# Eight-expert layer: the high and low parts of the next weights made piece by piece on VectorE, with two raw buffers

### What does this kernel compute?

```python
xg = xpad[buf]
h = jax.nn.gelu(jnp.einsum('ecd,edh->ech', xg, W1) + b1[:, None, :], approximate=False)
out = jnp.einsum('ech,ehd->ecd', h, W2) + b2[:, None, :]
w = rw_pad[buf, jnp.arange(E, dtype=jnp.int32)[:, None]]
weighted = out * w[..., None]
final = jnp.zeros((N + 1, C), xf.dtype).at[buf.reshape(-1)].add(weighted.reshape(-1, C))
```

### Which lines change?

The raw weights get a second buffer, so the raw weights of even and of odd experts lie apart, and a load waits for the preparation two experts back. In each of an expert's eight steps VectorE copies an eighth of the next weights' high parts (128x512), and subtracts for the low part of the eighth before; the eighth low part follows the last step, ahead of the next rows' low part. GpSimd no longer works on weights here; the very first expert's weights are prepared as before, ahead of the stage. The second even expert's raw weights are loaded at the start of the stage.

```diff
@@ -250,8 +250,8 @@
         s_full, s_done = signal("s_full", NA), signal("s_done", NA)
         psS = bank[0:3]
 
-        w_loaded = signal("w_loaded", 2, 32)
-        w_high, w_split = signal("w_high", 2), signal("w_split", 2)
+        w_loaded = [signal(f"w_loaded{i}", 1, 32) for i in range(2)]
+        first_high, w_split = sem("first_high"), signal("w_split", 2)
 
         def load_stacks(sp, b, g):
 
@@ -282,23 +282,11 @@
                                      1.0, LOWEST, ALU.add, ALU.max,
                                      top_score[g % 2][:, t, hd:hd + 1]).then_inc(s_done.sem, 1)
 
-        def load_weights(sp, pair, i):
+        def load_weights(sp, pair, i, w1_raw, w2_raw):
             sp.dma_start(w1_raw, w1.rearrange("e (c p) n -> e p c n", p=P)[pair * 2 + i]
-                         ).then_inc(w_loaded.sem, 16)
+                         ).then_inc(w_loaded[i].sem, 16)
             sp.dma_start(w2_raw, w2.rearrange("e (k p) n -> e p k n", p=P)[pair * 2 + i]
-                         ).then_inc(w_loaded.sem, 16)
-
-        def high_weights(dve, pair, i, w1_part, w2_part):
-            dve.wait_ge(w_loaded.sem, w_loaded.at(pair, i))
-            dve.tensor_copy(w1_part[0], w1_raw)
-            dve.tensor_copy(w2_part[0], w2_raw).then_inc(w_high.sem, 1)
-
-        def low_weights_1(pool, pair, i, w1_part):
-            pool.wait_ge(w_high.sem, w_high.at(pair, i))
-            pool.tensor_tensor(w1_part[1], w1_raw, w1_part[0], ALU.subtract)
-
-        def low_weights_2(pool, w2_part):
-            pool.tensor_tensor(w2_part[1], w2_raw, w2_part[0], ALU.subtract).then_inc(w_split.sem, 1)
+                         ).then_inc(w_loaded[i].sem, 16)
 
 
         with ExitStack() as embedding:
...
@@ -827,7 +815,7 @@
                 rounds2(sp, body)
 
                 sp.wait_ge(w_split.sem, w_split.at(0, 0))
-                load_weights(sp, 0, 1)
+                load_weights(sp, 0, 1, w1_raw, w2_raw)
                 for stored in h_stored:
                     sp.wait_ge(stored.sem, stored.at(NB - 1, 0))
 
...
@@ -1076,7 +1064,9 @@
                         elif what == "weights" and n == 0:
 
                             dve.wait_ge(p_full.sem, p_full.at(NB - 1, 2 * NU - 1))
-                            high_weights(dve, 0, 0, w1_first, w2_first)
+                            dve.wait_ge(w_loaded[0].sem, w_loaded[0].at(0, 0))
+                            dve.tensor_copy(w1_first[0], w1_raw)
+                            dve.tensor_copy(w2_first[0], w2_raw).then_inc(first_high, 1)
                         elif what == "heads":
                             dve.wait_ge(heads_turned.sem, heads_turned.at(b, n))
                             o = psM[:, :].rearrange("p (t h d) -> p t h d", t=NT, h=GH)
@@ -1147,9 +1137,11 @@
                                                ALU.subtract).then_inc(m_split.sem, 1)
                         elif what == "weights":
                             if n == 0:
-                                low_weights_1(pool, 0, 0, w1_first)
+                                pool.wait_ge(first_high, 1)
+                                pool.tensor_tensor(w1_first[1], w1_raw, w1_first[0], ALU.subtract)
                             else:
-                                low_weights_2(pool, w2_first)
+                                pool.tensor_tensor(w2_first[1], w2_raw, w2_first[0],
+                                                   ALU.subtract).then_inc(w_split.sem, 1)
                         elif what == "stats":
                             pool.wait_ge(moments_ready.sem, moments_ready.at(b, n))
                             pool.sem_inc(idle, 1)
@@ -1185,6 +1177,8 @@
         NP = E // 2
         w1_part = [w1_first, [t[:, :, :] for t in two("w1_part", [P, CH, HID], F32R)]]
         w2_part = [w2_first, [t[:, :, :] for t in two("w2_part", [P, KH, C], F32R)]]
+        w1_raws = [sb("w1_raw_even", [P, CH, HID], F32)[:, :, :], w1_raw]
+        w2_raws = [sb("w2_raw_even", [P, KH, C], F32)[:, :, :], w2_raw]
         b2_all = two("b2_all", [P, C], F32)
         taken = two("taken", [P, NS, ROW], F32)
         takenT = [two(f"takenT{i}_", [P, CH, CAP], F32R) for i in range(2)]
...
@@ -1231,9 +1226,9 @@
 
                 def next_weights(pair, i):
 
-                    sp.wait_ge(w_split.sem, w_split.at(pair, i - 1))
+                    sp.wait_ge(w_split.sem, w_split.at(pair, i - 2))
                     sp.sem_inc(idle, 1)
-                    load_weights(sp, pair, i)
+                    load_weights(sp, pair, i, w1_raws[i], w2_raws[i])
 
                 def load_rows(pair, i):
 
@@ -1247,11 +1242,15 @@
                                  ).then_inc(b2_loaded[i].sem, 16)
 
                 load_rows(0, 0)
-                with sp.Fori(0, NP - 1) as pair:
+                load_weights(sp, 1, 0, w1_raws[0], w2_raws[0])
+                with sp.Fori(0, NP - 2) as pair:
                     load_rows(pair, 1)
-                    next_weights(pair + 1, 0)
+                    next_weights(pair + 1, 1)
                     load_rows(pair + 1, 0)
-                    next_weights(pair + 1, 1)
+                    next_weights(pair + 2, 0)
+                load_rows(NP - 2, 1)
+                next_weights(NP - 1, 1)
+                load_rows(NP - 1, 0)
                 load_rows(NP - 1, 1)
 
             @block.tensor
...
@@ -1377,14 +1377,37 @@
                         dve.tensor_scalar(given[i][:, s, :], given[i][:, s, :], gate[i][:, s:s + 1], None,
                                           ALU.mult).then_inc(g_ready.sem, 1)
 
+                def piece(w1_at, w2_at, k):
+
+                    if k < KH // 2:
+                        return w1_at[:, k // 2, k % 2 * CAP:(k % 2 + 1) * CAP]
+                    at = 2 * (k - KH // 2)
+                    return w2_at[:, at:at + 2, :]
+
+                def high_piece(i, k):
+                    dve.tensor_copy(piece(w1_part[i][0], w2_part[i][0], k),
+                                    piece(w1_raws[i], w2_raws[i], k)).then_inc(w_high.sem, 1)
+
+                def low_piece(pair, i, k):
+                    dve.wait_ge(w_high.sem, w_high.at(pair, KH * i + k))
+                    last = dve.tensor_tensor(piece(w1_part[i][1], w2_part[i][1], k), piece(w1_raws[i], w2_raws[i], k),
+                                             piece(w1_part[i][0], w2_part[i][0], k), ALU.subtract)
+                    if k == KH - 1:
+                        last.then_inc(w_split.sem, 1)
+
                 def run_expert(pair, i, next_pair):
                     for k in range(KH):
                         low_hidden(pair, i, k)
-                        if k == 1 and next_pair is not None:
-
-                            dve.wait_ge(g_full.sem, g_full.at(pair, NS * i - 1))
-                            high_weights(dve, next_pair, 1 - i, w1_part[1 - i], w2_part[1 - i])
+                        if next_pair is not None:
+                            if k == 0:
+
+                                dve.wait_ge(g_full.sem, g_full.at(pair, NS * i - 1))
+                                dve.wait_ge(w_loaded[1 - i].sem, w_loaded[1 - i].at(next_pair, 0))
+                            high_piece(1 - i, k)
+                            if k:
+                                low_piece(next_pair, 1 - i, k - 1)
                     if next_pair is not None:
+                        low_piece(next_pair, 1 - i, KH - 1)
                         rows_and_gates(next_pair, 1 - i)
                     give(pair, i)
 
@@ -1397,12 +1420,7 @@
 
             @block.gpsimd
             def _(pool):
-                def prepare(pair, i):
-                    low_weights_1(pool, pair, i, w1_part[i])
-                    low_weights_2(pool, w2_part[i])
-
-                def run_expert(pair, i, prepare_next):
-                    prepare_next()
+                def run_expert(pair, i):
                     for s in range(NS):
                         pool.wait_ge(g_ready.sem, g_ready.at(pair, NS * i + s))
                         pool.sem_inc(idle, 1)
@@ -1417,11 +1435,9 @@
                             in_=given[i][:, s, :], in_offset=None, bounds_check=N + CAP - 1, oob_is_err=True,
                             compute_op=ALU.add).then_inc(scattered, 16)
 
-                with pool.Fori(0, NP - 1) as pair:
-                    run_expert(pair, 0, lambda: prepare(pair, 1))
-                    run_expert(pair, 1, lambda: prepare(pair + 1, 0))
-                run_expert(NP - 1, 0, lambda: prepare(NP - 1, 1))
-                run_expert(NP - 1, 1, lambda: None)
+                with pool.Fori(0, NP) as pair:
+                    run_expert(pair, 0)
+                    run_expert(pair, 1)
                 pool.wait_ge(scattered, added(NP - 1, 1))
 
 
```

More of the change, by code:

```diff
@@ L801, in _ @@
             def _(sp):
-                for s in [m_loaded, *h_stored, w_loaded]:
+                for s in [m_loaded, *h_stored, *w_loaded]:
                     sp.sem_inc(s.sem, s.credit)
-                load_weights(sp, 0, 0)
```

(7 more changed lines are left out.)

### What does the profiler show before the change?

One profiled execution on the slowest core, in us unless ns is written; L12 is line 12 of the kernel. 1 busy time (PEld: TensorE's weight loads), 2 busy tenths in 40 slices (PEclk: granted clock), 3 DMA queues, 4 the chain that ended last, 5 costly groups with the idle time before them and its releaser, 6 DMA issues. The chain is left out here.

```text
span 742.4 us, 12283 instructions
## 1 busy us (share of the span) xinstructions
PE 605.5 (82%) x3613; PEld 433.0 (58%) x3613; DVE 411.1 (55%) x1042; ACT 317.1 (43%) x564; POOL 268.0 (36%) x216
## 2 busy tenths in 40 slices
PE   2889994779989987998979988606898898898892
PEld 2879984545445443454435532405787787787782
DVE  5535452577657575676646651212666666666642
ACT  2134341327656545555646556203335335334340
POOL 7334531321100222020500240540584584584533
PEclk9979998679999999899989989856999999999997
DMA  8746579540393045613273000132335535535122
GB/s 263 167 151 215 211 171 195 145 171 2 59 115 59 30 82 103 95 35 57 79 90 57 29 28 3 54 113 72 111 68 135 156 64 134 156 64 134 44 30 28
DMA packets 49711, 73.79 MB, mean 99 GB/s; under 512 B 6520, under 2 KB 31443, under 8 KB 49680
## 3 DMA queue, kind: packets, MB, share of 16 engines
q1 hardware_dynamic: 38640, 57.12, 33.2%
q0 software_dynamic: 6288, 7.77, 6.3%
q10 hardware_dynamic: 4752, 8.52, 3.3%
HBM read 50.09 MB, written 23.72 MB: 99 GB/s over the span
## 5 line engine op out<-in xcount | busy, mean ns | idle before, releaser
L281 DVE CUSTOM_DVE_ANT_0 masked<-bank,rel 128x512 bf16<-128x512 f32 x256 | 168.5, 688 | 86.8 <-PE bank L272 84.0
L964 ACT ACTIVATE probs<-bank 128x512 f32<-128x512 f32 x256 | 138.8, 594 | 108.6 <-PE bank L873 103.7
L272 PE MATMUL bank<-k_stack,q_stack 126*128 126x512 f32 x256 | 111.0, 467 | 21.3 <-DMA k_stack<-parts 13.4
L1364 DVE TENSOR_TENSOR hidden<-act_raw,hidden 128x512 fp32r<-128x512 f32 x64 | 84.0, 1323 | 79.7 <-ACT hidden L1333 79.7
L272 PEld LDWEIGHTS bank<-k_stack,q_stack 126*128 126x128 f32 x256 | 51.4, 202 | 77.6 <-DVE top_score L281 46.1
L873 PE MATMUL bank<-q_stack,k_stack 128*128 128x512 f32 x256 | 94.3, 450 | 0.0
L1325 ACT ACTIVATE act_raw<-bank,b1T 128x512 f32<-128x512 f32 x64 | 43.8, 688 | 112.7 <-DVE hidden L1364 86.1
L1413 POOL DMA_INDIRECT out_dram<-given,taken x32 | 57.0, 1782 | 89.3 <-DVE given L1377 82.0
L1146 POOL TENSOR_TENSOR m_rows<-m_raw,m_rows 4x512 fp32r<-4x512 f32 x16 | 20.4, 1272 | 146.5 <-ACT m_raw L956 146.5
L886 PE MATMUL bank<-probs,v_aug 128*32 128x512 f32 x512 | 72.5, 642 | 0.0
L1174 POOL DMA_INDIRECT slots<-rows,slot_at x32 | 31.8, 992 | 55.7 <-DVE slot_at L1055 47.2
(11 more groups left out here) (166 smaller groups left out, 1288.3 us busy)
## 6 DMA issues: line engine op xcount, KB each, us to landing
x_tiles_in<-in_x_dram SPq DMA_DIRECT2D x16, 512.0 KB, 4.4
parts<-qk_part ACTq DMA_DIRECT2D x32, 256.0 KB, 2.3
q_stack<-parts SPq DMA_DIRECT2D x64, 128.0 KB, 4.1
k_stack<-parts SPq DMA_DIRECT2D x64, 128.0 KB, 6.0
x_tiles_in<-in_L_ffn_W_dram SPq DMA_DIRECT2D x8, 1024.0 KB, 5.0
h_and_ln<-in_L_ffn_W_dram SPq DMA_DIRECT2D x8, 1024.0 KB, 7.5
slots<-empty SPq DMA_DIRECT2D x8, 520.0 KB, 6.1
taken<-slots SPq DMA_DIRECT2D x8, 520.0 KB, 3.8
```

The costliest lines, as they stand in the source:

```text
L272: pe.matmul(psS[k % 3][:, :], q_stack[0:MROW, g, hd, t * P:(t + 1) * P], k_stack[0:MROW, g, hd, :], start=True, stop=True).then_inc(s_full ...
L281: dve.tensor_tensor_reduce(masked[k % 3][:, :], psS[k % 3][:, :], rel[:, first:first + T], 1.0, LOWEST, ALU.add, ALU.max, top_score[g % 2] ...
L964: act.activation(probs[n // GH % 2][:, hd, i, :], psP[(2 * k + i) % 3][:, :], ACT.Exp, scale=slope[g * GH + hd]).then_inc(p_done.sem, 1)
L1364: dve.tensor_tensor(hidden[1][:, k, :], act_raw[k % 2][:, :], hidden[0][:, k, :], ALU.subtract).then_inc(h_low.sem, 1)
```

### How fast was the old version?

| What | Value |
| --- | --- |
| span of the profiled execution | 742.4 us |
| granted TensorE clock, mean | 0.917 of full speed |
| busy over the span: TensorE, VectorE, ScalarE, GpSimd | 82%, 55%, 43%, 36% |
| chain that ended last, VectorE's low part of hidden (L1364) | 9% of the span |
| GpSimd, low part of W1 (L298), 128x2048, from 548 us on | 4.98 us each, 6 in all |
| GpSimd, low part of W2 (L301), 128x2048, from 548 us on | 5.02 us each, 6 in all |
| ScalarE's gelu (L1325) waiting for VectorE's low part (L1364), from 548 us on | 72.3 us |

### What did the forecast say?

With GpSimd out of the gelu loop, TensorE should set an expert's end: 5.63 us less about 1.0 leaves 4.6, less 0.7 gives 3.9 us, times seven 27 us, so 735 - 27 = 708 us, between 701 and 720.

### Did it help?

Run time went down by 3.5%.

The kernel after took 711.83 us (median of four, 708.64 to 714.57) against 737.88 us for the kernel before beside it: a ratio of 0.9645, 95% interval 0.9582 to 0.9707. That is about 26 us less. The profiled span went from 742.4 to 712.8 us, the mean granted clock from 0.917 to 0.919.

What follows compares the result with a forecast made beforehand.

Steps and rivals of the forecast that it cites:

- VectorE's pieces would fit in its idle time: Expert stage: eight quarter copies and eight subtractions per expert, 1.0 us per step, fit VectorE's 1.33 us idle between steps.
- a quarter copy costs at most a quarter of the whole one's 1.23 us: VectorE in the expert stage: each of eight quarter copies per expert takes at most 1.23 / 4 = 0.31 us.
- TensorE would then set the time of an expert: Expert stage, GpSimd's weight subtractions gone from seven experts: TensorE should set the end of an expert; no separate size.
- an expert would gain 3.9 us, 27 us in seven: Preparing against last expert: 5.63 us, less about 1.0 for turning rows, less 0.7, leaves 3.9 us; 27 us over seven.
- 0.7 us per expert would be lost: Expert's end: taken off 4.6 us for two last weight pieces ahead of next rows' low part, and scatters overlapping weight loads.
- a busier TensorE may lose clock: TensorE, busier after the change, may lose some clock; no own size, held by the range's upper end, 720 us.
- denser VectorE work and earlier loads would slow the scatters: Expert's end: weight loads beside scatters and VectorE's dense pieces slow GpSimd's scatters, so the next expert's rows come late.
- the way to a slower kernel: Late rows after slowed scatters: TensorE waits 5 us more per expert, 35 us in seven, giving 743 us; slower had 0.02.

### Why was the prediction right, and which steps of it missed?

The forecast was 708 us, between 701 and 720; 711.83 us were measured.

**The main cause.** The kernel became 26 us faster (0.9645 of before) because VectorE is no longer held for long in the loop that feeds TensorE: gelu on ScalarE, its copy, and VectorE's low part of hidden, on which the gelu two steps on waits. Before, two of those subtractions per expert met a GpSimd subtraction over weights of 5.0 us and took 3.6 us in place of 0.69. The two rows of one such meeting, on GpSimd and on VectorE, in the kernel before:

```profile
576.45 4.98 POOL L298 TENSOR_TENSOR w_part<-x_tiles_in,w_part 128x2048 fp32r<-128x2048 f32 x1
```

```profile
578.38 3.59 DVE L1364 TENSOR_TENSOR hidden<-act_raw,hidden 128x512 fp32r<-128x512 f32 x1 [1.43 <-ACT hidden L1333]
```

VectorE's instruction ends at 581.97 us, 0.54 us behind the end of GpSimd's at 581.43: it stood until the other was through, and then ran. The Trainium skill, SBUF — State Buffer, section "Who interferes with whom", says that a VectorE instruction with two SBUF inputs contends with a GpSimd instruction that reads SBUF, under an exclusive lock; the trace agrees with the wait to the end of the instruction, and what the lock guards inside the chip no run here shows.

Three further kernels show that the length of a hold is what counts. With two useless GpSimd subtractions per expert added to the changed kernel it took 762.7 us, 51 us more. With the low parts moved to VectorE, but whole and in one place, it took 741.3 us, no better than the 738.4 us before. With the work left on GpSimd, but in quarters, it took 717.0 us. So of the change's three parts the small pieces carry most of the gain, what is left for the change of engine is some 5 us (717.0 against 711.8 us; their intervals overlap, and the whole copies on VectorE also fell away between these two), and the second raw buffer shows no gain (709.9 us without it). The windows of the seven experts that prepare say the same, one profiled execution each and without the rest of the kernel: 194.83 us before, 174.51 with GpSimd's work in quarters, 166.96 after the change and 167.00 after it with one raw buffer.

Step by step:

- That VectorE's pieces would fit in its idle time held. It idled 1.33 us between two steps; the pieces leave 0.4 to 0.5 us of it in the early steps. At an expert's end VectorE has no idle time left, but by its waits TensorE stood for no VectorE instruction in the expert stage.
- That a quarter copy costs at most a quarter of the whole one's 1.23 us, 0.31 us, missed. It took 0.42 us, as a part of an instruction's time does not shrink with its size. The 0.1 us fitted in the idle time. The Trainium skill, VectorE: DVE Perf Modes, section "The TRN2 errata — SBUF-src ops pay a fixed extra latency per instruction", speaks of such a fixed cost, and the trace agrees: four times 0.42 is 1.68 against 1.23 us.
- That TensorE would then set the time of an expert held from one expert to the next. Its idle time over the seven preparing experts fell from 22.04 to 1.66 us, and in the last two of them it was busy for the whole 23.4 us. It did not hold for the first output addition, by which the forecast measured an expert's end: after the change VectorE runs from its last pieces to that addition without a wait.
- That an expert would gain 3.9 us, 27 us in seven, came out in the total, and in part by luck. From one expert's first subtraction to the next one's the gain was 27.83 - 23.85 = 3.98 us, with 27.87 us over the seven. But the forecast took its 3.9 us from the first subtraction to the first output addition, and there the gain was 22.82 - 19.78 = 3.04 us in the mean. Two misses offset each other. The expert that was read took 23.25 us and was one of the two with a lower clock; five of the seven took 22.5 to 22.6. And the rest, from the first output addition to the next expert's first subtraction, which the sum left as it was, became 0.94 us shorter per expert (5.01 to 4.08). VectorE's last pieces now delay that addition, and TensorE does not wait for it. Before, TensorE began the next expert's products 0.64 us behind the addition, which stood at 705.85 us; after, 0.46 us ahead of the one at 653.32:

```profile
706.49 0.39 PE L176 MATMUL bank<-takenT,w_part 128*128 128x512 f32 x1
```

```profile
652.86 0.47 PE L176 MATMUL bank<-takenT,q_stack 128*128 128x512 f32 x1
```

- That 0.7 us per expert would be lost to work at an expert's end and to scatters beside loads was a guess, and no wait of TensorE answers to either.
- That a busier TensorE may lose clock missed in its sign. The clock in these experts was lower before: two of the seven windows had a mean granted clock of 0.94, and after the change all had 1.00. In the kernel before, TensorE idled 1.90 us for VectorE at 696 to 698 us, and behind that the clock stood near its lower level of 1.2 GHz (0.52 of full speed) for 3.4 us (window and length, busy time of TensorE, its weight loads, VectorE, ScalarE and GpSimd, granted clock, DMA share, GB/s):

```profile
698.20:701.60 3.40, 3.34 (x15) 3.34 (x16) 0.74 (x3) 2.48 (x5) 0.00 (x0) 0.52 0.02 5
701.60:706.00 4.40, 4.40 (x38) 4.40 (x38) 3.14 (x9) 1.54 (x3) 0.00 (x0) 0.98 0.00 0
```

- That denser VectorE work and earlier loads would slow the scatters did not come about. A scatter's issue on GpSimd took 1578 ns in the mean after and 1782 before, and its longest fell from 2767 to 1814 ns. So the way to a slower kernel that the forecast had named, scatters late by enough to make TensorE wait 5 us more per expert, was not taken.

### What carries over to other kernels?

When two engines exclude each other for a whole instruction, cut the long instruction of the one that has time, before moving its work: four pieces in place of one brought 21 of 26 us here, while that engine was busy 18% longer on this work. Work moved into a loop should fit step by step in the idle time that the loop's rows show; here the same work in one place brought nothing. And read a stretched row against the other engine's timeline: rows that end just behind another engine's instruction point to a wait and not to a slower run, and cutting that instruction tests it.

### What did the runs show beyond that?

VectorE's copies between buffers in SBUF (the on-chip memory) are held by GpSimd as its subtractions are: a 128x512 copy that takes 0.42 us took 4.79 us beside a GpSimd subtraction of 128x2048. It seems to go the other way too. In the kernel before, the last scatter issue of an expert, which ran beside VectorE's two whole copies, took 2.5 to 2.8 us. In its last two experts, where no copies ran beside it, it took 1.63 and 1.54 us, and with copies in pieces the longest took 1.81 us.

An idle stretch of TensorE does not always cost clock, even of one length in one kernel. With VectorE's whole subtractions, 3.22 us of idle time that ended at 658.44 us were followed by a clock of 1.00 for the next 5.7 us, and 3.21 us that ended at 600.27 us by 3.4 us at 0.50. In the kernel before, it fell to 0.52 behind 1.90 us. What decides between the two was not tried.
